# Attention and GRU pipeline on one core: the candidate's state product moved behind the even taps, the pair taps cut in two runs, and the next group's edge and row maximum made adjacent

## What was changed

TensorE: the three products of `ps_ghn` move from behind `pair_taps(0, 3)` to behind the last even taps, ahead of `weigh(0)`. The pair taps are cut at 3 and 5 rather than 3 and 6, and `ps_spread`'s transposes move from behind `flip(3)` to behind `weigh(3)`. ScalarE copies `probT(3)` right behind `probT(2)`, then widens the denominators, then makes `n_hi`. VectorE takes the moments of group t + 2 ahead of `n_lo`, and the row maximum of group p's first graph right behind its edge addition, ahead of `aT` and `y`. GpSimd makes `rstd2` of group t ahead of `rstd1` of group t + 2, which before stood between its edges 2 and 3.

```diff
@@ GpSimd
-                        if b == (1 if isinstance(t, int) and t == -1 else 2) and has(t + 2):
+                        if b == 1 and isinstance(t, int) and t == -1:
                             rstd(mv1, ve1, rstd1, moments1, var1_made, rstd1_made, t + 2)
...
-                elif has(t + 2):
-                    rstd(mv1, ve1, rstd1, moments1, var1_made, rstd1_made, t + 2)
                 if has(t):
                     rstd(mv2, ve2, rstd2, moments2, var2_made, rstd2_made, t)
+                if has(t + 2) and not (isinstance(t, int) and t == -1):
+                    rstd(mv1, ve1, rstd1, moments1, var1_made, rstd1_made, t + 2)
@@ ScalarE
                 copy_probT(2)
-                if has(l):
-                    groups(act, nmp_full, l)
-                    groups(act, gin_full, l - 1)
-                    nc.scalar.activation(n_hi[:, :], ps_nmp, ACT.Copy).then_inc(n_hi_made, 1)
+                copy_probT(3)
                 if has(t):
...
-                copy_probT(3)
+                if has(l):
+                    groups(act, nmp_full, l)
+                    groups(act, gin_full, l - 1)
+                    nc.scalar.activation(n_hi[:, :], ps_nmp, ACT.Copy).then_inc(n_hi_made, 1)
@@ VectorE
                 even_columns()
+                if has(t + 2):
+                    moments_1(t + 2, q)
                 if has(l):
...
                                      ).then_inc(n_lo_made, 1)
-                if has(t + 2):
-                    moments_1(t + 2, q)
...
                 if not opening:
                     add_edge(p, 0)
+                    row_max(p, 0)
...
                                             ALU.mult, ALU.add).then_inc(y_made, 1)
-                if not opening:
-                    row_max(p, 0)
@@ TensorE
                 even_taps(5, EVEN_TAPS)
+                if has(l) and not closing(t):
+                    groups(pe, edge_added, t, G)
+                    groups(pe, ghn_made, l - 1)
+                    three(ps_ghn, W_HN, h2T, True, True).then_inc(ghn_full, 1)
...
                 pair_taps(0, 3)
-                if has(l) and not closing(t):
-                    groups(pe, edge_added, t, G)
-                    groups(pe, ghn_made, l - 1)
-                    three(ps_ghn, W_HN, h2T, True, True).then_inc(ghn_full, 1)
                 flip(3)
+                pair_taps(3, 5)
...
+                if not opening:
+                    scores(p, 0, 1 - q)
+                weigh(2)
+                weigh(3)
                 if has(t):
                     groups(pe, rden_widened, t)
...
                     last.then_inc(spread_full, 1)
-                pair_taps(3, 6)
...
-                if not opening:
-                    scores(p, 0, 1 - q)
-                weigh(2)
-                weigh(3)
-                pair_taps(6, EVEN_TAPS)
+                pair_taps(5, EVEN_TAPS)
```

More of the change, by code:

```diff
@@ L1192, in step @@
                 pair_taps(0, 3)
-                if has(l) and not closing(t):
-                    groups(pe, edge_added, t, G)
-                    groups(pe, ghn_made, l - 1)
-                    three(ps_ghn, W_HN, h2T, True, True).then_inc(ghn_full, 1)
                 flip(3)
+                pair_taps(3, 5)
+                if isinstance(t, int) and t == -1:
+                    setup(2, 4)
+                    values(0)
+                    setup(4, SU)
+                if not opening:
+                    scores(p, 0, 1 - q)
+                weigh(2)
+                weigh(3)
                 if has(t):
```

## The program it belongs to

```python
h = relu(layernorm(x))
q, k, v = heads(h @ W_q.T), heads(h @ W_k.T), heads(h @ W_v.T)
s = einsum('bhid,bhjd->bhij', q, k) / 4 + adj * W_e
x = x + (softmax(where(adj, s, -inf)) @ v) @ W_o.T
h = relu(layernorm(x)); xc = transpose(h)
x_conv = relu(bn2(conv17(relu(bn1(conv1(xc))))) + xc)
s = h @ w_se.T + b_se
x_nmp = (exp(-dist(s)) * adj) @ relu(h @ w_msg.T + b_msg)
gi, gh = [x_conv, x_nmp] @ w_ih.T + b_ih, h @ w_hh.T + b_hh
r, z = sigmoid(gi_r + gh_r), sigmoid(gi_z + gh_z)
out = x + (1 - z) * tanh(gi_n + r * gh_n) + z * h
```

## Where the time went without the edit

| what | value |
|---|---|
| median of 3 runs | 626.69 us |
| profiled execution, its own time / its span | 624.51 us / 622.7 us |
| mean granted TensorE clock | 0.973 of full speed |
| TensorE matmul busy | 566.6 us, 91% |
| VectorE / ScalarE / GpSimd busy | 459.2 (74%) / 478.1 (77%) / 469.1 us (75%) |
| mean row maximum of one graph (VectorE, L779) | 1215 ns |
| TensorE waiting for probT at L1108, as its longest wait | 14.9 us in 16 waits |
| from one start of the adjacency transposes (L975) to the next, in the middle | 311.94 to 346.81, 34.87 us |

### Its profile

The page is one execution under the profiler, slowest core; times in us unless marked ns, Lnnn a source line. Parts: engine busy times, 40 slices in busy tenths (PEclk is TensorE's granted clock), DMA queues, the critical chain, the costliest instruction groups (busy, mean ns, idle before and its releaser), DMA issues. The chain is left out here.

```text
span 622.7 us, 14938 instructions
## 1 busy us (share of the span) xinstructions
PE 566.6 (91%) x4922; PEld 505.7 (81%) x4922; DVE 459.2 (74%) x968; ACT 478.1 (77%) x1550; POOL 469.1 (75%) x338
## 2 busy tenths in 40 slices
PE   3564899999999999999999999999999999999995
PEld 2453888889898888888898888888898888888884
DVE  3683588787887878787887878787887878776444
ACT  2374696969787896969797897969697887959541
POOL 6948186978979696978979696978879696963150
PEclk9869699999999999999999999999999999999998
DMA  6919181826446281926345281917355371900000
GB/s 202 228 59 192 61 179 35 204 63 172 91 132 121 93 177 34 207 63 173 81 143 111 102 168 34 213 58 179 75 151 102 113 140 35 220 20 12 8 20 17
DMA packets 51532, 69.85 MB, mean 112 GB/s; under 512 B 4537, under 2 KB 38992, under 8 KB 47280
## 3 DMA queue, kind: packets, MB, share of 16 engines
q1 hardware_dynamic: 51504, 69.50, 46.1%
HBM read 48.32 MB, written 20.97 MB: 111 GB/s over the span
## 5 line engine op out<-in xcount | busy, mean ns | idle before, releaser
L539 ACT ACTIVATE prob<-prob,minus_max 128x128 f32<-128x128 f32 x512 | 198.2, 397 | 10.9 <-DVE minus_max L779 10.9
L418 POOL TENSOR_TENSOR prob<-prob,neg 128x1024 f32<-128x1024 f32 x64 | 157.9, 2467 | 5.0
L414 POOL TENSOR_TENSOR prob<-adj_t,we 128x1024 f32<-128x1024 f32 x64 | 124.0, 1938 | 14.1 <-PE ps_t L1096 9.4
L539 ACT ACTIVATION_READ_ACCUMULATOR prob<-prob,minus_max 128x1 f32 x512 | 100.2, 196 | 0.0
L779 DVE TENSOR_REDUCE minus_max<-prob 128x8 f32<-128x1024 f32 x64 | 77.7, 1215 | 1.2
L1096 PE MATMUL ps_t<-ident,prob 128*128 128x128 f32 x512 | 69.0, 278 | 2.0 <-ACT probT L550 2.0
L550 ACT ACTIVATE probT<-ps_t 128x512 f32<-128x512 f32 x128 | 69.0, 595 | 0.0
L737 DVE TENSOR_TENSOR prob<-ps_s,prob 128x1024 f32<-128x1024 f32 x48 | 57.8, 1203 | 14.1 <-PE ps_s L1007 14.0
L1096 PEld LDWEIGHTS ps_t<-ident,prob 128*128 128x128 f32 x512 | 57.6, 142 | 8.9 <-issue 3.4
L477 POOL TENSOR_TENSOR late<-ghn,late 128x512 f32<-128x512 f32 x15 | 24.3, 1619 | 39.2 <-issue 36.6
L1108 PE MATMUL ps_s<-probT,v_pad 128*32 128x128 f32 x1024 | 39.2, 278 | 14.9 <-ACT probT L550 14.9
(11 more groups left out here) (217 smaller groups left out, 1731.3 us busy)
## 6 DMA issues: line engine op xcount, KB each, us to landing
Q<-qk_dram SPq DMA_DIRECT2D x64, 256.0 KB, 4.4
qk_dram<-q_split SPq DMA_DIRECT2D x16, 512.0 KB, 2.8
qk_dram<-k_split SPq DMA_DIRECT2D x16, 512.0 KB, 3.5
K<-qk_dram SPq DMA_DIRECT2D x32, 256.0 KB, 7.5
K<-qk_dram SPq DMA_DIRECT2D x64, 128.0 KB, 8.0
xt<-in_x_dram SPq DMA_DIRECT2D x16, 256.0 KB, 4.1
adj_t<-in_adj_dram SPq DMA_DIRECT2D x16, 256.0 KB, 2.7
xr<-in_x_dram SPq DMA_DIRECT2D x16, 256.0 KB, 2.8
```

What stands on the lines that cost most here:

```text
L414: gp.tensor_tensor(prob[:, b], adj_t[:, parity, b].unsqueeze(1).broadcast_to([P, H, P]), we[:, :].unsqueeze(2).broadcast_to([P, H, P]), AL ...
L418: gp.tensor_tensor(prob[:, b], prob[:, b], neg[:, b].unsqueeze(1).broadcast_to([P, H, P]), ALU.add).then_inc(edge_made, 1)
L539: last = nc.scalar.activation(prob[:, b, h], prob[:, b, h], ACT.Exp, bias=minus_max[:, b, h:h + 1], accum_out=sums[:, b, h:h + 1])
```

## Measured

Run time went up by 1.5%.

The changed kernel takes 636.26 us (median of 4 runs, 634.35 to 637.95) against 626.83 us of the kernel before on the same chip; the ratio is 1.0148, with a 95% interval of 1.0112 to 1.0184. It is slower by 9.4 us.

The account below looks back on a forecast made before the run. TensorE was taken to bound each 34.87 us step, ScalarE nearly as tight. A later projection (+0.15 to +0.35 us) and a closed ScalarE gap (-0.3 to -0.46 us) gave -2 us over 16 steps: 624.7 us, range 617 to 632 us.

Parts of the forecast that it names:

- the state product fills that: TensorE ahead of the weighings: the moved product (0.70 us) fills most of the 0.82 us idle, alone 16 x 0.7 = 11 us.
- The row maximum gives most of it back: VectorE between edge addition and aT: 1.2 us more, projection 0.15 us later, or about 0.2 us beyond that; TensorE waits about 1 us.
- The term of 0.2 us for the low part of the messages: Ahead of the projection: about 0.2 us more delay if the low part waits for its high part, made last by ScalarE.
- the other terms: Projection delay without the low part: 1.2 us row maximum - 0.73 us freed VectorE idle - 0.32 us slack = 0.15 us.
- 0.73 - 0.2 us: VectorE ahead of the edge addition: earlier scores free 0.73 us of idling, less about 0.2 us if the low part waits.
- the slack: Between aT's end at 340.03 and the output projection's start at 340.35 before the change: 0.32 us.
- ScalarE's gap of 0.46 us: ScalarE's wait for the candidate: should mostly close as normalising and the gate's rescaling end earlier, -0.3 to -0.46 us a step.
- the return that I forecast: Gain on ScalarE from the earlier second residual and gate rescaling, which mostly close its gap: -0.3 to -0.46 us a step.
- The sum: Whole step: +0.15 to +0.35 and -0.3 to -0.46 us, together about -0.13 us, -2 us over 16 steps.
- The rival that ended slower, at 632.3 us: ScalarE's closed gap brings nothing, projection wait 0.35 us above the gain, 16 x 0.35 = 5.6 us; slower by over 0.5%: chance 0.23.

## Review

### Why the prediction was wrong

The main cause of the loss is VectorE's new order: the row maximum of the next group's first graph (1.22 us) ahead of `aT`, for which TensorE's output projection waits. With that one operation put back behind `y` the changed kernel took 622.84 us instead of 636.26 us; moved alone in the kernel before it made 642.96 us out of 627.27 us.

- **TensorE idles once a step, 0.82 us, at the second weighing; the state product fills that, worth 0.7 us a step or 11 us in all.** The filling happened: the wait of 14.9 us in 16 waits fell to 4.1 us in 2. Its worth was too high. With the state product moved alone the kernel took 626.69 us and won nothing, because TensorE then waited for the widened denominators (0.34 us idle, 0.49 us from start to start). With these widened earlier as well it took 618.97 us, 0.48 us a step.
- **The row maximum gives most of it back as a wait of about 1 us ahead of the projection, which starts 0.15 to 0.35 us later than before.** The mechanism and the wait were right: 0.93 us idle in the step shown, 14.4 us in 15 waits. The delay was sized too small. Counted from ScalarE's second copy of the probabilities the projection starts 0.53 us later (11.23 us against 10.70 us). The term of 0.2 us for the low part of the messages, which makes the upper bound of 0.35 us, was right: VectorE waits 0.23 us for `n_hi`. The missing 0.18 us lie in the other terms. The row maximum puts 1.24 us between the edge addition and `aT` and not 1.2 us (2.38 us from start to start against 1.14 us). The edge addition starts 0.45 us earlier, counted from the same copy, not 0.73 - 0.2 us. And the slack was 0.26 us, not 0.32 us, since the projection starts 0.06 us after `aT` ends: 1.24 - 0.45 - 0.26 = 0.53 us.
- **In return the gate's rescaling comes earlier and ScalarE's gap of 0.46 us ahead of the candidate's tanh mostly closes, -0.3 to -0.46 us a step.** This is the step that failed. The second residual did come earlier: it starts 1.29 us behind the projection instead of 1.73 us, and the gate's first rescaling starts 1.00 us after the gate's tanh instead of 1.31 us. But in 10 of 13 middle steps the gap stayed, 0.40 to 0.56 us against 0.38 or 0.46 us before, and ScalarE took 18.00 us from the gate's tanh to the second copy of the probabilities against 17.91 us before. There the rescaling of z on VectorE ran beside GpSimd's product for the candidate and lasted 1.50 us instead of 0.42 us (the stretch), and the operations behind it in VectorE's order, the candidate's sum among them, started late. In the three steps without the stretch the gap was gone or 0.16 us, the way from the gate's tanh to that copy took 17.62 us and the step 35.2 us instead of 35.6 us: the lower end of the return that I forecast (0.29 us), in three steps of thirteen. With GpSimd's product held back until z was rescaled the stretch went, but the candidate's sum came no earlier than in the kernel before (3.57 us behind the gate's tanh in both), and the kernel took 633.60 us. So the stretch hides a gain of at most about 0.42 us a step and is not the main cause.
- **The sum.** Forecast were +0.15 to +0.35 and -0.3 to -0.46 us a step. Measured in a stretched step were +0.53 from the copy to the projection, +0.13 from there to the gate and +0.09 on ScalarE from the gate's tanh to the copy: +0.75 us. The +0.13 had no term in the forecast. 0.1 us of it is that the first products behind the projection start 0.91 us after it and not 0.81 us; that shows in every kernel read here whose projection starts 0.06 us behind the end of `aT`, also in the one with the row maximum put back.
- **The rival that ended slower, at 632.3 us,** said that ScalarE's closed gap brings nothing and the wait costs 0.35 us more than is gained. In ten steps of thirteen its first half came true, though because the gap did not close, and its price was too low: 0.53 + 0.13 us. The three other steps are 0.34 us longer than before (35.20 us against 34.86 us), but that this equals the price is luck, since they have the return of 0.29 us that the rival denies. The range ended at 632 us, just short of the rival's own figure.

The Trainium skill has a rule that bears on the stretch, in "SBUF — State Buffer", section "Who interferes with whom": a `tensor_scalar` of VectorE that reads through both ports and a GpSimd instruction exclude each other for the length of the whole instruction. The trace agrees that one waits the other out: the stretched rescaling ends at 357.21, 0.29 us after GpSimd's product at 356.92, and in the step where VectorE took 0.41 us GpSimd took 1.68 us, against 1.28 us in the kernel whose product starts only behind the rescaling.
The same section of the Trainium skill says that whoever issues first gets the ports. The recorded starts don't show it: in both steps GpSimd's record begins 0.12 us ahead of VectorE's (355.59 and 355.71, 391.23 and 391.35), and the outcomes are opposite.

Open stays why the meeting goes against VectorE with the row maximum ahead of `aT` (10 of 13 middle steps in the changed kernel, median 1497 ns alone) and in no middle step with the old order (at most 424 ns in any step with the row maximum put back). Putting GpSimd's reciprocal deviations back in their old order did not change it (1.50 us, 637.67 us).

### What to carry to other kernels

- Before an operation is moved ahead of another on an engine that is not the bottleneck, find the next consumer on the bottleneck engine and its slack. Here it was 0.26 us of slack plus 0.45 us of earlier start, against an operation that takes 1.24 us, and the order cost 13.4 us, the stretch that comes with it included.
- A gap that is filled on the bottleneck engine brings only what the engines behind it can follow. Look for the next wait when everything arrives earlier: 0.34 us at the denominators ate all of a gain of 8 us until ScalarE's order was changed with it.
- A return that hangs on how two engines' instructions meet is not safe to count. Here the forecast return came in 3 steps of 13.
- Instructions of two engines that meet in the changed kernel may have met before. Here GpSimd's product took 1.67 us instead of 1.28 us in the kernel before too, and the candidate waited for it.

### What the hardware showed that was not expected

One instruction of VectorE, 128x512 in single precision from SBUF to SBUF, lasts 0.42 us or 1.50 us depending on a product of GpSimd beside it, at offsets of their recorded starts that agree within 0.02 us. Which of the two engines loses differs from step to step within one execution of the changed kernel: either VectorE's 0.42 us becomes 1.50 us and GpSimd's product takes 1.33 us, or GpSimd's takes 1.68 us and VectorE's stays. Both can be long in one step: with GpSimd's old order put back the product took 1.55 us and the rescaling 1.50 us.

The loss was not free on GpSimd either. In the middle steps of the kernel before the product takes 1.67 us, where 1.28 us was measured without the meeting, and the candidate's sum on VectorE waits for its end by 0.29 to 0.48 us. The product lasts 0.39 us longer, and up to that much of ScalarE's gap of 0.38 to 0.46 us is owed to it, an estimate that no run tests. In the changed kernel the sum starts 3.69 us after the gate's tanh in the steps where VectorE loses and 3.28 us after it where GpSimd loses.
